# Second attention of a transformer kernel: score and maxima passes of even and odd heads on two row groups of TensorE

## The chip, the cores and the metric

One NeuronCore of a Trainium2 chip runs the whole program. The metric is the device time of one execution in microseconds (us); of the kernel before, three runs are at hand. Everything said of single instructions comes from one more, profiled execution.

## What is computed

The reference is a chain of four blocks over x of 32 sequences x 512 tokens x 256 channels in float32: a bucketed local attention with an MLP, a mixture of experts (8 experts, the best 2, with a capacity), a second, dense attention, and the experts again. Only the second attention is touched. Cut to what matters:

```python
B, S, D = x.shape                      # 32, 512, 256; x is normalized over D before
Q = (x @ Wq + bq).reshape(B, S, H, Hd) # 16 heads of 16
K = (x @ Wk + bk).reshape(B, S, H, Hd)
V = (x @ Wv + bv).reshape(B, S, H, Hd)
scores = jnp.einsum('bqhd,bkhd->bhqk', Q, K) * Hd ** -0.5
scores = scores + slopes[h] * (k - q)  # a linear bias, one slope for each head
attn = softmax(scores)
out = jnp.einsum('bhqk,bkhd->bqhd', attn, V).reshape(B, S, D) @ Wo + bo
```

## The kernel before

The program runs four phases one after the other; `phase_alibi` (line 1237 on) is the second attention. It works on one sequence in a *period*, and its stages are pipelined over sequences: in period i the stage F (normalize, transpose, q and k projections) works on sequence i+2, S (v projection, row maxima of the scores) on i+1, A (scores, exp, products with v) on i, O (output projection, second normalization, router logits) on i-1, C (ranks of the router) on i-2. Periods run from -2 to 33; the stages A and S are both at work in the 31 periods 0 to 30. A loop instruction holds two periods.

A period has 32 *units*. For each engine the order of work is written out by hand: in unit u TensorE (PE) runs two score matmuls, in odd units then a product with v, then the unit's maxima matmuls, then at most one *other job* of the table `MISC`. The other jobs are v (2), cum, n (4), mT (2), tT (2), nT (2), qk (4), y (2), zT (2) and logit; 11 stand in even and 11 in odd units. All engines keep to this order and wait for each other on semaphores, one pair (`full`, `free`) for each PSUM bank.

- **Scores** (L1657): for a head and a block of 128 keys, a float32r matmul of 103 rows with 512 columns into bank 0 or 1. ScalarE (ACT) takes exp of it (L1444) into `pr`. Two in each unit.
- **Maxima** (L1670): for a head and a block of 128 queries the same scores the other way round, 102 rows, into banks 2, 3 and 4 in turn; VectorE (DVE) reduces each bank to one maximum (L1506, 512 elements for each of 128 partitions) into `nm`. 64 in a period, spread by `max_jobs`: 3 in two units over the first 8 and the last 3 units, 48 over the 21 between.
- **Products** (L1584): four heads on four groups of 32 columns of the array, bank 5.
- **Other jobs**: banks 6 and 7 in turn. A job may start only when the job two before it has been read out. q and k are split into a high and a low part: after the qk matmuls (L1619) ACT writes the high part (L1465) and DVE then the low part (L1516), which frees the bank. The n jobs (transposes L1623) are read by DVE (L1540, L1542), the mT jobs (maxima transposed, L1606) by ACT.

The rows of a score matmul are three blocks of 16 for even heads (q high x k high, q high x k low, q low x k high), the same three for odd heads, and 6 rows for the bias, and row 102 for the maximum. `KS` holds two heads in one pair slot, and `QS` holds zeros in the rows of the other parity; both are set to zero once by memsets (L1387, L1388, L1481, L1482). `stack_half` fills them by 12 DMAs for each half of the heads, `m_row` (L1325) writes the maxima.

The code around the change:

```python
JM = Turns([(job, 6 + n % 2) for n, (_, job, _) in enumerate(MISC)])
JS = Turns([(("s", n), 2 + n % 3) for n in range(2 * UNITS)])
```

Of the kernel before, what the change touches and what calls it, by code (L numbers as in the profile page):

```python
# [1236 lines left out]
def phase_alibi(nc, ctx, used, a, d, out):  # L1237
# [8 lines left out]

    ROWS = STACK + 6
    MISC = [(2, ("v", 0), "S"), (3, ("v", 1), "S"), (4, "cum", "C"), (5, ("n", 0), "O"), (6, ("n", 1), "O"), (7, ("n", 2), "O"),
# [4 lines left out]
    AT = {job: u for u, job, _ in MISC}  # L1253
    JM = Turns([(job, 6 + n % 2) for n, (_, job, _) in enumerate(MISC)])
    JS = Turns([(("s", n), 2 + n % 3) for n in range(2 * UNITS)])
    JA = Turns([(("st", n), n % 2) for n in range(2 * UNITS)])
    JO = Turns([(("o", g), 5) for g in range(NG)])

    def max_jobs(u):


        first, last, jobs = 8, 3, NH * TT
        rest = UNITS - first - last

        def before(v):
            busy = min(v, first) + max(0, v - (UNITS - last))
            return 3 * busy // 2 + (jobs - 3 * (first + last) // 2) * min(max(0, v - first), rest) // rest

        done = (before(u), before(u + 1))
        return range(*done)  # L1270

    def sb(name, shape, dt=F32):
        return ctx.enter_context(nc.sbuf_tensor("b_" + name, shape, dt))

    bank, full, free = banks(nc, ctx, used, "b")
    outputs = bank[5]

# [13 lines left out]
    parts = [sb(f"parts{n}", [P, 2, T], F32R) for n in range(2)]  # L1291
    QS, KS = ([sb(f"{n}{p}", [P, heads, T], F32R) for p in range(2)] for n, heads in (("QS", NH), ("KS", NPAIR)))
    VP = [sb(f"VP{p}", [P, TT, NH, 2 * HD]) for p in range(2)]
# [29 lines left out]
    def m_row(sp, f, buf, s):  # L1323

        sp.dma_start(QS[buf][ROWS:ROWS + 1, 8 * f:8 * f + 8, :].bitcast(F32), mT[f][:, :].bitcast(F32)).then_inc(m_in[f], 16)  # L1325

    @block.sync
    def _(sp):
        load_all(sp, S["weights"], loads)
        sp.dma_start(x[:], rows(d["x1"], 0)).then_inc(S["x_in"], 16)  # L1330
        sp.wait_ge(S["casts"], 64)

        def period(i, p, on_now):
# [20 lines left out]
            if "F" in on_now:  # L1354
                after(sp, stacked[1], 16 * HALF_DMAS * (i + 2))
                apart(sp, S["sp_passed"])
                for m in range(4):
                    sp.wait_ge(free[JM.bank(("qk", m))], JM.drained(n, ("qk", m)))
                    apart(sp, S["sp_passed"])
                    sp.dma_start(bounce["qk"[m // 2]][:, (m % 2) * P:(m % 2 + 1) * P, :].rearrange("s p n -> p s n"),  # L1360
                                 parts[m % 2][:].bitcast(F32)).then_inc(bounced[m % 2], 16)
                for k in range(2):
                    sp.wait_ge(bounced[k], 32 * (i + 3))
                    apart(sp, S["sp_passed"])
                after(sp, S["pv_done"], NG * TT * i + 8)
# [18 lines left out]
    def _(pool):  # L1384
        V = nc.gpsimd
        V.memset(half[:], -0.5)
        V.memset(QS[1][:].bitcast(F32), 0.0)  # L1387
        V.memset(KS[1][:].bitcast(F32), 0.0)  # L1388
        V.memset(VP[1][:], 0.0).then_inc(S["zeroed"], 1)
        pool.wait_ge(S["zeroed"], 2)  # L1390
        for p in range(2):
            pool.dma_start(KS[p][STACK:ROWS + 1, :, :], a["c_alibi_k"]).then_inc(S["casts"], 16)
            pool.dma_start(QS[p][STACK:ROWS, :, :], a["c_alibi_q"]).then_inc(S["casts"], 16)
        chain_f = Chain(S["poolF_own"], pool, 1, S["pool_passed"])
# [25 lines left out]
    def _(act):  # L1420
# [9 lines left out]
        def copy_group(s, g):  # L1430
            act.wait_ge(S["pv_done"], TT * (NG * s + g + 1))
            A.activation(oT[:, g, :], outputs[:], ACT.Copy).then_inc(free[5], 1)  # L1432

        def period(i, p, on_now):
            n = i + 2
            for u in range(UNITS):
# [8 lines left out]
                if u == AT["mT", 1] and "A" in on_now:  # L1445
                    after(act, m_in[1], 16 * i)
                    copy(n, ("mT", 1), mT[1][:, :], NH // 2)
# [18 lines left out]
                if u == AT["mT", 0] and "S" in on_now:  # L1466
                    after(act, m_in[0], 16 * (i + 1))
                    copy(n, ("mT", 0), mT[0][:, :], NH // 2)
# [7 lines left out]
    def _(dve):  # L1476
# [19 lines left out]
        def period(i, p, on_now):  # L1496
            n = i + 2
            for u in range(UNITS):
                for k in max_jobs(u) if "S" in on_now else ():
                    if k == 0 and "A" in on_now:  # L1500
                        dve.wait_ge(full[JM.bank(("mT", 0))], JM.turn(n - 1, ("mT", 0)))
                    if k == 32 and "A" in on_now:
                        dve.wait_ge(full[JM.bank(("mT", 1))], JM.turn(n, ("mT", 1)))
                    at, h, t = JS.bank(("s", k)), k // TT, k % TT
# [63 lines left out]
    def _(pe):  # L1568
# [5 lines left out]
        def products(i, p, slot):  # L1574
# [6 lines left out]
            if kt == 0:  # L1581
                pe.wait_ge(free[5], JO.turn(i, ("o", g)))
            for s in range(HG):
# [10 lines left out]
        def extra(i, p, job):  # L1594
# [6 lines left out]
            elif kind == "mT":  # L1601
                s, last = (i + 1, 31) if k == 0 else (i, 63)
                for q in (last - 1, last):
# [16 lines left out]
            elif kind == "n":  # L1620
                pe.wait_ge(free[5], JO.drained(i - 1, ("o", NG - 1)))
                for g in range(NG):
# [18 lines left out]
            if kind not in ("cum", "logit"):  # L1641
                ins.then_inc(full[JM.bank(job)], 1)

        def period(i, p, on_now):
            n = i + 2
            todo = {u: (job, stage) for u, job, stage in MISC}
            for u in range(UNITS):
                g, kt, e = u // 8, u % 8 // 2, u % 2
                if "A" in on_now:
                    if u % 16 == 0:  # L1650
                        pe.wait_ge(m_in[u // 16], 16 * (i + 1))
                        if u == 16:
                            pe.wait_ge(stacked[1], 16 * HALF_DMAS * (i + 1))
                    for s in range(2):
                        k = JA.bank(("st", 2 * u + s))
                        pe.wait_ge(free[k], JA.turn(i, ("st", 2 * u + s)))
                        M.matmul(bank[k][:], KS[p][0:ROWS + 1, 2 * g + e, kt * P:(kt + 1) * P],  # L1657
                                 QS[p][0:ROWS + 1, HG * g + 2 * e + s, :], start=True, stop=True).then_inc(full[k], 1)
                if u % 2 == 1:
# [4 lines left out]

                for k in max_jobs(u) if "S" in on_now else ():
                    at, h, t = JS.bank(("s", k)), k // TT, k % TT
                    if k % 32 == 0:
                        pe.wait_ge(stacked[k // 32], 16 * HALF_DMAS * (i + 2))
                    pe.wait_ge(free[at], JS.turn(i + 1, ("s", k)))
                    M.matmul(bank[at][:], QS[1 - p][0:ROWS, h, t * P:(t + 1) * P], KS[1 - p][0:ROWS, h // 2, :],  # L1670
                             start=True, stop=True).then_inc(full[at], 1)
                if u in todo:
# [28 lines left out]
def shape_constants():  # L1701
# [76 lines left out]
```

## Time and profile before

| what | value |
|---|---|
| median of 3 runs | 6547.37 us (6526.88 to 6548.58) |
| the profiled execution's own time | 6541.32 us |
| its span | 6539.5 us |
| PE busy | 6049.3 us, 93% |
| DVE busy | 3825.4 us, 58% |
| ACT busy | 2778.2 us, 42% |
| mean granted clock of TensorE | 0.953 |

The span is 1.8 us under the profiled execution's time, and that time is 6 us under the median. Busy time is the union of instructions in flight. The end of a matmul is modelled, so that PE shows as busy even where it streams nothing; how far apart two instructions start says more. The second attention covers about 3386 to 6116 us of the span.

### The profile page before, as it was taken

To read this page: it belongs to the slowest core of one execution; us is meant where nothing else is said; L and a number is where in the kernel's file an instruction comes from. 1 tells how busy PE (TensorE), PEld (TensorE's weight loads), DVE (VectorE), ACT (ScalarE), POOL (GpSimd) and SP (SyncE) were. 2 spreads that over 40 slices of the span, in tenths; PEclk is the share of its full clock that TensorE was granted. 3 is DMA by queue.
4 is the path that set the end of the run, shared out by engine and by line. 5 is a ranking of instruction groups with operands and counts; after the bars stand their busy time and mean duration, and the time that the engine had idled before them with its cause. 6 is when DMAs were issued, how large, how long until landed. Compare 5 with 4: busy or idle time off the path is not lost. (4 is left out here: it accounts for less than half of the span.)

```text
span 6539.5 us, 116089 instructions
## 1 busy us (share of the span) xinstructions
PE 6049.3 (93%) x34560; PEld 3886.2 (59%) x34560; DVE 3825.4 (58%) x12571; ACT 2778.2 (42%) x5345; POOL 1645.6 (25%) x1492
## 2 busy tenths in 40 slices
PE   4899999999999999987978999999999999999699
PEld 2566666666666666657964555555555555554598
DVE  4555555555555555534546777777777777775354
ACT  1333344433333344323323555555555555555233
POOL 1122222222222222223541122222222222221355
PEclk7999999999999999998988999999999999999799
DMA  8554445544444455305655545455544444442255
GB/s 204 109 103 105 103 105 111 111 100 102 95 93 87 90 98 98 66 23 128 150 116 96 96 98 98 98 98 99 97 97 92 86 85 85 85 85 49 66 108 89
DMA packets 480244, 638.35 MB, mean 98 GB/s; under 512 B 59694, under 2 KB 301764, under 8 KB 479655
## 3 DMA queue, kind: packets, MB, share of 16 engines
q1 hardware_dynamic: 418048, 562.49, 42.4%
q0 software_dynamic: 61632, 68.47, 6.1%
q8 instruction: 339, 5.55, 0.4%
q14 instruction: 225, 1.84, 0.1%
HBM read 342.27 MB, written 320.34 MB: 101 GB/s over the span
## 5 line engine op out<-in xcount | busy, mean ns | idle before, releaser
L1506 DVE TENSOR_REDUCE b_nm<-b_bank 128x1 f32<-128x512 f32 x2048 | 1295.2, 682 | 471.5 <-PE b_bank L1670 447.8
L1444 ACT ACTIVATE b_pr<-b_bank 128x512 f32<-128x512 f32 x2048 | 1109.6, 595 | 722.7 <-PE b_bank L1657 709.3
L727 DVE CUSTOM_DVE_ANT_0 l_bank<-l_bank,l_mask_q 128x192 f32<-128x192 f32 x2048 | 680.4, 384 | 808.0 <-PE l_bank L862 735.6
L1657 PE MATMUL b_bank<-b_QS,b_KS 103*128 103x512 f32 x2048 | 861.1, 486 | 28.2 <-issue 16.3
L1670 PE MATMUL b_bank<-b_KS,b_QS 102*128 102x512 f32 x2048 | 775.7, 451 | 75.9 <-DVE b_nm L1506 50.1
L635 ACT ACTIVATE l_pr<-l_bank 128x384 f32<-128x384 f32 (+2 forms) x1280 | 531.7, 425 | 634.6 <-PE l_bank L837 625.0
L1670 PEld LDWEIGHTS b_bank<-b_KS,b_QS 102*128 102x128 f32 x2048 | 368.5, 195 | 669.7 <-issue 453.4
L1584 PE MATMUL b_bank<-b_pr,b_VP 128*32 128x512 f32 x4096 | 581.2, 641 | 0.2 <-ACT b_oT L1432 0.2
L1657 PEld LDWEIGHTS b_bank<-b_QS,b_KS 103*128 103x128 f32 x2048 | 379.7, 197 | 255.2 <-ACT b_pr L1444 139.6
L837 PE MATMUL l_bank<-l_QS,l_KS 97*128 97x384 f32 (+2 forms) x1280 | 524.8, 417 | 0.0
L939 PE MATMUL l_bank<-l_nT,l_w 128*128 128x512 f32 x1024 | 493.4, 604 | 28.5 <-ACT l_mT L623 21.9
L872 PE MATMUL l_bank<-l_w,l_parts 128*128 128x256 f32 x2048 | 478.6, 379 | 0.0
L872 PEld LDWEIGHTS l_bank<-l_w,l_parts 128*128 128x128 f32 x2048 | 389.1, 190 | 148.5 <-issue 107.1
L623 ACT ACTIVATE l_parts<-l_bank,l_bf 128x512 f32<-128x512 f32 x256 | 175.9, 687 | 701.8 <-PE l_bank L939 701.8
L862 PE MATMUL l_bank<-l_KS,l_QS 96*128 96x192 f32 x2048 | 424.1, 309 | 46.2 <-DVE l_nm L727 24.2
L835 PE MATMUL l_bank<-l_mask_k,l_identb 128*128 128x384 bf16 (+2 forms) x1280 | 389.3, 304 | 57.8 <-ACT l_pr L635 21.2
L862 PEld LDWEIGHTS l_bank<-l_KS,l_QS 96*128 96x128 f32 x2048 | 322.9, 196 | 146.7 <-issue 80.8
L1229 PE MATMUL e__bank<-e_w2p,e_h 128*128 128x256 f32 x3072 | 384.4, 285 | 0.7 <-DVE e_h L1171 0.7
L1215 PE MATMUL e__bank<-e_xT,e_w1p 128*128 128x512 f32 x1536 | 365.3, 394 | 11.7 <-DVE e_xT L1160 11.7
L1229 PEld LDWEIGHTS e__bank<-e_w2p,e_h 128*128 128x128 f32 x3072 | 372.7, 192 | 1.3 <-DVE e_h L1171 1.1
L281 POOL DMA_INDIRECT d_queue<-b_z,b_idx x256 | 253.0, 988 | 459.2 <-DVE b_idx L245 375.7
L1215 PEld LDWEIGHTS e__bank<-e_xT,e_w1p 128*128 128x128 f32 x1536 | 287.7, 190 | 70.0 <-issue 12.5
(229 smaller groups left out, 8814.3 us busy)
## 6 DMA issues: line engine op xcount, KB each, us to landing
l_QS<-d_q_parts SPq DMA_DIRECT2D x384, 128.0 KB, 7.2
l_KS<-d_k_parts SPq DMA_DIRECT2D x384, 128.0 KB, 7.7
b_QS<-d_q_parts SPq DMA_DIRECT2D x384, 128.0 KB, 6.8
b_KS<-d_k_parts SPq DMA_DIRECT2D x384, 128.0 KB, 7.3
e_x<-d_queue SPq DMA_DIRECT2D x64, 520.0 KB, 4.5
d_q_parts<-l_parts SPq DMA_DIRECT2D x64, 512.0 KB, 2.7
d_k_parts<-l_parts SPq DMA_DIRECT2D x64, 512.0 KB, 2.7
d_q_parts<-b_parts SPq DMA_DIRECT2D x64, 512.0 KB, 2.7
```

The source lines that it names most:

```text
L635: A.activation(pr[0:nk, slot % 2, 2 * e:2 * e + 2, 0:nq], bank[e][0:nk, 0:2 * nq].rearrange("p (h q) -> p h q", h=2), ACT.Exp).then_inc(fr ...
L727: ins = V.tensor_tensor_reduce(of_head, of_head, mask_q[:], 1.0, -3e38, ALU.add, ALU.max, nm[:, t, 2 * hp + e:2 * hp + e + 1])
L837: M.matmul(to, KS[p][0:STACK + 1, hp, kt * P:kt * P + nk], QS[p][0:STACK + 1, 2 * hp:2 * hp + 2, q0:q1], start=False, stop=True).then_inc( ...
L862: ins = M.matmul(bank[at][:, e * QW:(e + 1) * QW], QS[p][0:STACK, 2 * hp + e, t * P:(t + 1) * P], KS[p][0:STACK, hp, t * P:t * P + QW], st ...
L872: ins = M.matmul(bank[5 + q][:, t % 2 * C:(t % 2 + 1) * C], G[m % 4][:, t * P:(t + 1) * P], w2[:, m, :], start=m == 0 and t % 2 == 0, stop ...
L1215: ins = M.matmul(bank[k][:], w1[at][:, wp, c, m * P:(m + 1) * P], xT[:, xp, c, :], start=(c, wp, xp) == parts[0], stop=(c, wp, xp) == part ...
L1229: ins = M.matmul(bank[k][:, t % 2 * C:(t % 2 + 1) * C], h[:, hp, m, t * P:(t + 1) * P], w2[at][:, wp, m, :], start=(m, hp, wp) == parts[0] ...
L1444: A.activation(pr[:, slot % 2, 2 * (u % 2) + s, :], bank[k][:], ACT.Exp).then_inc(free[k], 1)
L1506: V.tensor_reduce(nm[:, t, h:h + 1], bank[at][:], AX.X, ALU.max, negate=True).then_inc(free[at], 1)
L1584: ins = M.matmul(outputs[32 * s:32 * s + 32, :], VP[p][:, kt, HG * g + s, :], pr[:, slot % 2, s, :], start=kt == 0, stop=kt == TT - 1)
L1657: M.matmul(bank[k][:], KS[p][0:ROWS + 1, 2 * g + e, kt * P:(kt + 1) * P], QS[p][0:ROWS + 1, HG * g + 2 * e + s, :], start=True, stop=True) ...
L1670: M.matmul(bank[at][:], QS[1 - p][0:ROWS, h, t * P:(t + 1) * P], KS[1 - p][0:ROWS, h // 2, :], start=True, stop=True).then_inc(full[at], 1)
```

## The change

- Even heads take partitions 0 to 52 of `QS` and `KS`, odd heads 64 to 116: three blocks of 16, four bias rows, one row for the maximum. A score matmul has 53 rows, a maxima matmul 52. `QS` shrinks from 16 to 8 slots. The four big memsets go, eight DMAs (four before) bring the bias rows, `m_row` sends two DMAs instead of one.
- In each unit the order is: score of the even head, maximum of an odd head, score of the odd head, maximum of the even head; a second pair of maxima, where the unit has one, follows. All this comes before the product with v.
- A pair of maxima goes to two neighbouring banks, (2, 3) or (4, 5) in turn, and one DVE instruction reduces both (1024 elements for each partition, two results). There are 32 pairs in a period: none in units 0, 4 and 29, two in units 14, 21 and 28, one in each other unit.
- Products go to bank 6. All other jobs go to bank 7, so that each waits until the one before it has been read out.

```diff
-    JM = Turns([(job, 6 + n % 2) for n, (_, job, _) in enumerate(MISC)])
-    JS = Turns([(("s", n), 2 + n % 3) for n in range(2 * UNITS)])
+    FIRST = (0, P // 2)
+    BIAS, ROWS = 3 * HD, 3 * HD + 4
+    JM = Turns([(job, 7) for _, job, _ in MISC])
+    JS = Turns([(("s", n), 2 + 2 * (n % 2)) for n in range(NPAIR * TT)])
     JA = Turns([(("st", n), n % 2) for n in range(2 * UNITS)])
-    JO = Turns([(("o", g), 5) for g in range(NG)])
+    JO = Turns([(("o", g), 6) for g in range(NG)])
...
-        V.memset(QS[1][:].bitcast(F32), 0.0)
-        V.memset(KS[1][:].bitcast(F32), 0.0)
...
-                    V.tensor_reduce(nm[:, t, h:h + 1], bank[at][:], AX.X, ALU.max, negate=True).then_inc(free[at], 1)
+                    V.tensor_reduce(nm[:, k % TT, to:to + 5:4], both[at][:], AX.X, ALU.max, negate=True).then_inc(free[at], 1)
...
+        def score(i, p, u, s):
+            hp, kt, k = 2 * (u // 8) + u % 2, u % 8 // 2, JA.bank(("st", 2 * u + s))
+            pe.wait_ge(free[k], JA.turn(i, ("st", 2 * u + s)))
+            M.matmul(bank[k][:], of_parity(KS[p], s, ROWS + 1)[:, hp, kt * P:(kt + 1) * P], of_parity(QS[p], s, ROWS + 1)[:, hp, :],
+                     start=True, stop=True).then_inc(full[k], 1)
+
+        def maximum(i, p, k, e):
+            hp, t, at = k // TT, k % TT, JS.bank(("s", k))
+            if e == 1:
+                if k % 16 == 0:
+                    pe.wait_ge(stacked[k // 16], 16 * HALF_DMAS * (i + 1))
+                pe.wait_ge(free[at], JS.turn(i, ("s", k)))
+            ins = M.matmul(both[at][:, e, :], of_parity(QS[p], e, ROWS)[:, hp, t * P:(t + 1) * P], of_parity(KS[p], e, ROWS)[:, hp, :],
+                           start=True, stop=True)
+            if e == 0:
+                ins.then_inc(full[at], 1)
...
+                todo_max = [(k, 1 - s) for k in max_jobs(u) for s in range(2)] if "S" in on_now else []
+                for s in range(2):
+                    if "A" in on_now:
+                        score(i, p, u, s)
+                    for k, e in todo_max[s:len(todo_max) if s else 1]:
+                        maximum(i + 1, 1 - p, k, e)
```

## Rows read from the trace of the kernel before

**Rows 1.** Busy time by stretch (PE, PEld, DVE, ACT, POOL), clock, DMA: two periods

```profile
4389.80:4471.00 81.20, 75.58 (x383) 41.03 (x383) 59.77 (x145) 43.04 (x81) 17.73 (x17) 1.00 0.50 99
4471.00:4552.30 81.30, 78.77 (x381) 42.49 (x381) 56.86 (x131) 43.04 (x81) 17.68 (x17) 0.95 0.51 98
```

**Rows 2.** Timeline of PE over a period: start, length, instruction, count, idle before

```profile
4389.98 0.64 PE L1657 MATMUL b_bank<-b_QS,b_KS 103*128 103x512 f32 x2
...
4400.35 0.82 PE L1657 MATMUL b_bank<-b_QS,b_KS 103*128 103x512 f32 x2
...
4410.16 0.73 PE L1657 MATMUL b_bank<-b_QS,b_KS 103*128 103x512 f32 x2
...
4422.34 1.88 PE L1619 MATMUL b_bank<-b_tT,b_wqk 128*128 128x512 f32 x4
...
4443.97 0.60 PE L1606 MATMUL b_bank<-b_ident,b_nm 128*8 128x128 f32 x4
...
4456.76 0.60 PE L160 MATMUL b_bank<-b_ident,b_z 128*128 128x128 f32 x4
...
4471.02 0.72 PE L1657 MATMUL b_bank<-b_QS,b_KS 103*128 103x512 f32 x2 [2.38 <-issue]
```

**Rows 3.** Waits from 4000 to 5500 us: in total, times, longest

```profile
PEld b_bank L1670 <- DVE b_nm L1506: 80.1, 155, 1.6
```

**Rows 4.** Timeline of PE, units 9, 27 and 28

```profile
4411.82 0.49 PE L1670 MATMUL b_bank<-b_KS,b_QS 102*128 102x512 f32 x1
...
4457.11 0.71 PE L1657 MATMUL b_bank<-b_QS,b_KS 103*128 103x512 f32 x2
4457.76 1.06 PE L1584 MATMUL b_bank<-b_pr,b_VP 128*32 128x512 f32 x8
4458.75 0.73 PE L1670 MATMUL b_bank<-b_KS,b_QS 102*128 102x512 f32 x2
4459.32 0.60 PE L160 MATMUL b_bank<-b_ident,b_z 128*128 128x128 f32 x4
```

**Rows 5.** Timeline of PE in the first attention: mask and score matmuls

```profile
1515.07 0.33 PE L835 MATMUL l_bank<-l_mask_k,l_identb 128*128 128x384 bf16 x1
1515.10 0.47 PE L837 MATMUL l_bank<-l_QS,l_KS 97*128 97x384 f32 x1
...
1519.21 0.24 PE L835 MATMUL l_bank<-l_mask_k,l_identb 64*64 64x128 bf16 x1
1519.38 0.27 PE L837 MATMUL l_bank<-l_QS,l_KS 97*64 97x128 f32 x1
```

**Rows 6.** Timeline of DVE: the last reader of the first qk job

```profile
4425.04 0.75 DVE L1516 SCALAR_TENSOR_TENSOR b_parts<-b_bank,b_bqk,b_parts 128x512 fp32r<-128x512 f32 x1 [1.45 <-ACT b_parts L1465]
```

**Rows 7.** Timelines of PE and DVE: job mT1, and the reader of job n2

```profile
4409.81 0.60 PE L1606 MATMUL b_bank<-b_ident,b_nm 128*8 128x128 f32 x4
...
4411.89 0.42 DVE L1542 TENSOR_TENSOR b_on<-b_bank,b_sums 128x256 f32<-128x256 f32 x1
```

**Rows 8.** Timeline of PE in the last periods: scores of odd units, no maxima

```profile
6003.63 1.28 PE L1657 MATMUL b_bank<-b_QS,b_KS 103*128 103x512 f32 x2 [0.32 <-ACT b_pr L1444]
...
6008.25 1.28 PE L1657 MATMUL b_bank<-b_QS,b_KS 103*128 103x512 f32 x2 [0.32 <-ACT b_pr L1444]
...
6040.39 0.99 PE L1657 MATMUL b_bank<-b_QS,b_KS 103*128 103x512 f32 x2 [0.51 <-ACT b_pr L1444]
...
6043.55 0.99 PE L1657 MATMUL b_bank<-b_QS,b_KS 103*128 103x512 f32 x2 [0.51 <-ACT b_pr L1444]
```

**Rows 9.** Timeline of DVE: seven reductions in a row

```profile
4453.89 4.27 DVE L1506 TENSOR_REDUCE b_nm<-b_bank 128x1 f32<-128x512 f32 x7
```

**Rows 10.** Start of the phase (SP, DVE timelines), and DMA issue: KB, us to landing

```profile
3393.01 0.47 SPq L1330 DMA_DIRECT2D b_x<-d_x  x1
...
3402.49 1.41 DVE L138 BATCH_NORM_STATS2 b_stF<-b_x 128x6 f32<-128x256 f32 x4
...
b_x<-d_x SPq DMA_DIRECT2D x32, 512.0 KB, 6.1
```

More of the change, by code:

```diff
@@ L362, in stack_half, with stack_pairs @@
             sp.dma_start(KS[to:to + HD, 4 * half:4 * half + 4, kcol:kcol + T].bitcast(F32), by_head["k"][k, half, e]).then_inc(sem, 16)
+def stack_pairs(sp, QS, KS, half, bounce, sem):
+    by_head = {k: v.rearrange("s (f a e d) n -> s f e d a n", f=2, e=2, d=HD) for k, v in bounce.items()}
+    for blk, (q, k) in enumerate(((0, 0), (0, 1), (1, 0))):
+        for e in range(2):
+            to = P // 2 * e + HD * blk
+            for dst, name, part in ((QS, "q", q), (KS, "k", k)):
+                sp.dma_start(dst[to:to + HD, 4 * half:4 * half + 4, :].bitcast(F32), by_head[name][part, half, e]).then_inc(sem, 16)
 HALF_DMAS = 12
@@ L1253, in phase_alibi @@
     AT = {job: u for u, job, _ in MISC}
-    JM = Turns([(job, 6 + n % 2) for n, (_, job, _) in enumerate(MISC)])
-    JS = Turns([(("s", n), 2 + n % 3) for n in range(2 * UNITS)])
+    JM = Turns([(job, 7) for _, job, _ in MISC])
+    JS = Turns([(("s", n), 2 + 2 * (n % 2)) for n in range(NPAIR * TT)])
     JA = Turns([(("st", n), n % 2) for n in range(2 * UNITS)])
-    JO = Turns([(("o", g), 5) for g in range(NG)])
+    JO = Turns([(("o", g), 6) for g in range(NG)])
     def max_jobs(u):
-        first, last, jobs = 8, 3, NH * TT
+        first, last, jobs = 8, 3, NPAIR * TT
         rest = UNITS - first - last
@@ L1266, in before, with column, of_parity @@
             busy = min(v, first) + max(0, v - (UNITS - last))
-            return 3 * busy // 2 + (jobs - 3 * (first + last) // 2) * min(max(0, v - first), rest) // rest
-        done = (before(u), before(u + 1))
-        return range(*done)
+            return 3 * busy // 4 + (jobs - 3 * (first + last) // 4) * min(max(0, v - first), rest) // rest
+        return range(before(u), before(u + 1))
+    def column(hp, e):
+        return 8 * (hp // 4) + 4 * e + hp % 4
+    def of_parity(stack, e, rows):
+        return stack[FIRST[e]:FIRST[e] + rows]
     def sb(name, shape, dt=F32):
         return ctx.enter_context(nc.sbuf_tensor("b_" + name, shape, dt))
-    bank, full, free = banks(nc, ctx, used, "b")
-    outputs = bank[5]
+    both = {n: ctx.enter_context(nc.psum_tensor(f"b_bank{n}", [P, 2, 512], F32)) for n in (2, 4)}
+    bank = {n: ctx.enter_context(nc.psum_tensor(f"b_bank{n}", [P, 512], F32)) for n in (0, 1, 6, 7)}
+    full, free = ([semaphore(nc, used, f"b_{what}{n}") for n in range(8)] for what in ("full", "free"))
+    outputs = bank[6]
     ident = sb("ident", [P, P])
@@ L1291, in phase_alibi @@
     parts = [sb(f"parts{n}", [P, 2, T], F32R) for n in range(2)]
-    QS, KS = ([sb(f"{n}{p}", [P, heads, T], F32R) for p in range(2)] for n, heads in (("QS", NH), ("KS", NPAIR)))
+    QS, KS = ([sb(f"{n}{p}", [P, NPAIR, T], F32R) for p in range(2)] for n in ("QS", "KS"))
     VP = [sb(f"VP{p}", [P, TT, NH, 2 * HD]) for p in range(2)]
@@ L1323, in m_row @@
     def m_row(sp, f, buf, s):
-        sp.dma_start(QS[buf][ROWS:ROWS + 1, 8 * f:8 * f + 8, :].bitcast(F32), mT[f][:, :].bitcast(F32)).then_inc(m_in[f], 16)
+        for e in range(2):
+            at = FIRST[e] + ROWS
+            sp.dma_start(QS[buf][at:at + 1, 4 * f:4 * f + 4, :].bitcast(F32), mT[f][4 * e:4 * e + 4, :].bitcast(F32)).then_inc(m_in[f], 16)
     @block.sync
@@ L1391, in _ @@
         for p in range(2):
-            pool.dma_start(KS[p][STACK:ROWS + 1, :, :], a["c_alibi_k"]).then_inc(S["casts"], 16)
-            pool.dma_start(QS[p][STACK:ROWS, :, :], a["c_alibi_q"]).then_inc(S["casts"], 16)
+            for e in range(2):
+                k0 = FIRST[e] + BIAS
+                pool.dma_start(KS[p][k0:k0 + 5, :, :], a["c_alibi_k"][e]).then_inc(S["casts"], 16)
+                pool.dma_start(QS[p][k0:k0 + 4, :, :], a["c_alibi_q"][e]).then_inc(S["casts"], 16)
         chain_f = Chain(S["poolF_own"], pool, 1, S["pool_passed"])
@@ L1431, in copy_group @@
             act.wait_ge(S["pv_done"], TT * (NG * s + g + 1))
-            A.activation(oT[:, g, :], outputs[:], ACT.Copy).then_inc(free[5], 1)
+            A.activation(oT[:, g, :], outputs[:], ACT.Copy).then_inc(free[6], 1)
         def period(i, p, on_now):
@@ L1445, in period @@
                 if u == AT["mT", 1] and "A" in on_now:
-                    after(act, m_in[1], 16 * i)
+                    after(act, m_in[1], 32 * i)
                     copy(n, ("mT", 1), mT[1][:, :], NH // 2)
@@ L1466, in period @@
                 if u == AT["mT", 0] and "S" in on_now:
-                    after(act, m_in[0], 16 * (i + 1))
+                    after(act, m_in[0], 32 * (i + 1))
                     copy(n, ("mT", 0), mT[0][:, :], NH // 2)
@@ L1501, in period @@
                         dve.wait_ge(full[JM.bank(("mT", 0))], JM.turn(n - 1, ("mT", 0)))
-                    if k == 32 and "A" in on_now:
+                    if k == 16 and "A" in on_now:
                         dve.wait_ge(full[JM.bank(("mT", 1))], JM.turn(n, ("mT", 1)))
-                    at, h, t = JS.bank(("s", k)), k // TT, k % TT
+                    at, to = JS.bank(("s", k)), column(k // TT, 0)
                     dve.wait_ge(full[at], JS.turn(i + 1, ("s", k)))
-                    V.tensor_reduce(nm[:, t, h:h + 1], bank[at][:], AX.X, ALU.max, negate=True).then_inc(free[at], 1)
+                    V.tensor_reduce(nm[:, k % TT, to:to + 5:4], both[at][:], AX.X, ALU.max, negate=True).then_inc(free[at], 1)
                 if "F" in on_now:
@@ L1581, in products @@
             if kt == 0:
-                pe.wait_ge(free[5], JO.turn(i, ("o", g)))
+                pe.wait_ge(free[6], JO.turn(i, ("o", g)))
             for s in range(HG):
@@ L1601, in extra @@
             elif kind == "mT":
-                s, last = (i + 1, 31) if k == 0 else (i, 63)
+                s, last = (i + 1, 15) if k == 0 else (i, 31)
                 for q in (last - 1, last):
@@ L1620, in extra @@
             elif kind == "n":
-                pe.wait_ge(free[5], JO.drained(i - 1, ("o", NG - 1)))
+                pe.wait_ge(free[6], JO.drained(i - 1, ("o", NG - 1)))
                 for g in range(NG):
@@ L1647, in period @@
             for u in range(UNITS):
-                g, kt, e = u // 8, u % 8 // 2, u % 2
                 if "A" in on_now:
                     if u % 16 == 0:
-                        pe.wait_ge(m_in[u // 16], 16 * (i + 1))
+                        pe.wait_ge(m_in[u // 16], 32 * (i + 1))
                         if u == 16:
                             pe.wait_ge(stacked[1], 16 * HALF_DMAS * (i + 1))
[L1654 to L1658, printed above, removed]
+                todo_max = [(k, 1 - s) for k in max_jobs(u) for s in range(2)] if "S" in on_now else []
[4 more added lines that the diff above has]
+                        maximum(i + 1, 1 - p, k, e)
                 if u % 2 == 1:
@@ L1663, in period @@
                         products(i - 1, 1 - p, NG * TT - 1)
[L1665 to L1671, printed above, removed]
                 if u in todo:
```

19 lines of the change are left out of this document (6 added, 13 removed).

## The prediction

> **What bounds the kernel now.** I read the busy time by stretch first. In a period of 81.2 us DVE is busy for 59.8 us, ACT for 43.0 and PE for 75.6 [rows 1]. PE's figure is too high, as a matmul's tail counts: two matmuls of 512 columns last 0.73 us together and one 0.49 [rows 4], so that a second one costs 0.24. In the waits over 1500 us (18.4 periods) PE's weight loads for the maxima wait 80 us for DVE [rows 3], 4.4 us a period. So none of the three is the bound throughout: PE's hand-written order is, with DVE as the bound in two stretches. The second attention runs at this pace in 31 periods; what changes elsewhere is small.
>
> The timeline of PE then gives the stretches of a period [rows 2]: unit 0 to unit 4 takes 10.4 us, unit 4 to unit 9 9.8, unit 9 to the first qk job 12.2, from there to job mT0 (unit 20) 21.6, to zT0 (unit 26) 12.8, and to the end 11.7 (PE falls idle at 4468.6, since 2.38 of idle time end at 4471.02; that gap, once in a loop of two periods, stays). The sum is 78.5 us without the gap.
>
> **What the change removes.** In a pair block four matmuls (two scores, two maxima) take 0.96 us now. If two row groups stream side by side they take 0.48. Is that so? No row here shows two row groups at once. The nearest is the product with v: eight float32 passes on four column groups last 1.06 us [rows 4], where four passes over the whole array last 1.88 (the qk job of [rows 2]), so column groups overlap fully. I take 0.24 for a pair, and for the bound from the other side 0.48 (no overlap). The Trainium skill, page "TensorE: Matmul & The Clock Gate", section "Part 3: Packing small matmuls", has 3.07 times for four row groups rather than 4; by it a pair would take 0.31, the 32 pairs of blocks' 64 slots 4.5 us more, and the sum below up to 140 us more if all of that lay on the path.
>
> DVE: seven reductions last 4.27 us [rows 9], 0.60 a piece, of which 512 elements are some 0.53. One over two banks then comes to 1.13 instead of 1.20, 2.2 us a period less. The four memsets at the start go too. DVE's first statistics start at 3402.49, and x, issued at 3393.01 for 0.47 us with 6.1 us to landing, is there at 3399.6 [rows 10]: 2.9 us less, once. The eight bias DMAs go out from POOL in the time that its memsets took. The second `m_row` DMA costs SP's queue about 0.7 us beside at least five units before the row is read: nothing. Without that cover it would delay unit 0 by 0.7.
>
> **What it adds: mode switches.** A product (column groups) between scores and maxima (whole array) costs extra. Scores to product is 0.65 us where two matmuls stream for 0.48; product to maxima is 0.99, where its stream is some 0.8 [rows 4]. That is about 0.2 for each switch. Scores on half the rows become a mode of their own. A 64-row matmul of 128 columns is followed by a 128-row one after 0.17 us, where a 384-column one between equal modes is followed after 0.03 [rows 5]; so 0.14 at least, and 0.2 is what I take. Now a product's two switches are all. Afterwards each of 11 jobs in even units has two more, each of 11 in odd units one more: 33 a period, 6.6 us. Bounds: 0, if the drain falls into waits, and 0.2 each.
>
> **What it adds: one bank for the other jobs.** The first qk job starts at 4422.34 [rows 2]; DVE, which follows ACT as its reader, ends at 4425.79 [rows 6], 3.45 after the start. The next job may not start sooner than 3.5. On PE qk streams 1.7, then a switch, a pair block and a switch: 2.6. PE stalls 0.9 in the even units 14, 16, 18 and 20. At unit 14, with two pairs, 0.7 of it; but then unit 15's maxima wait for DVE, which was held up behind the qk part, and they stand ahead of a score now: 0.5 more.
>
> Now the stretches:
> - Units 0 to 4: six maxima slots of 0.24 go (1.4), three switches come (0.6), some of the waits on DVE go (0.3): 9.3 us.
> - Unit 4 to 9: DVE's router work lies here, and job mT1 now starts at 4409.81 while DVE reads job n2 until 4412.31 [rows 7], 11.96 after unit 4's start. On one bank mT1 must wait for that. DVE starts its chain 1.0 sooner, as maxima stand ahead of the product, and saves 0.2; n0, which must wait until DVE has read cum, costs 0.7. So mT1 starts at 11.5, and unit 9 comes 0.6 later: 12.1 us, 2.3 more.
> - Unit 9 to qk0: 12 maxima slots go (2.9), six switches come (1.2), waits on DVE go (0.8): 9.7.
> - qk0 to mT0: 6.4, 7.0, 7.0 and 3.5 us from job pair to job pair: 23.9, 2.3 more.
> - mT0 to zT0: DVE bounds it. Seven reductions over two banks save 0.5, and about 1.2 in which DVE waited for PE: 11.1.
> - To the end: 9 slots go (2.2), four switches come (0.8), and ACT takes over: two units without maxima and jobs take 3.16 us by the loop of scores and exp [rows 8], so units 28, 30 and 31 give back 1.3: 11.6.
>
> The sum is 77.7 instead of 78.5: 0.8 less a period, 25 us over 31, and 3 at the start.
>
> **The clock.** It stands at 1.00 of full (2.4 GHz) in one period and at 0.95 in the next [rows 1], which begins after the idle gap [rows 2]. In the last periods the array does only scores and products. There it ran at 1.2 GHz from one odd unit to the next in 4.62 us with just 0.32 of wait, and later at 2.4 in 3.16 [rows 8]. So light work without a gap can stay at the lower level, 1.46 for each us. The change makes PE's work lighter in this sense: half the slots are gone, and it stands idle for 2.6 us ahead of mT1 (more than the gap now) and 0.9 in each qk unit. No row shows the clock under this load. Between nothing and 13 us more at 1.2 GHz (from the logit job to unit 2, and unit 5 to 10) I take 8, times 0.46 is 3.7, of which a third hides behind DVE: 2.5 us a period. The lower bound is 0, the upper 6.
>
> **Sum.** Minus 0.8 plus 2.5 is 1.7 us a period, 53 us over 31, less 3: plus 50. The profiled execution took 6541.3 us (span 6539.5 and 1.8 around it), 6 under the median; so 6591, and against the median 6597.
>
> **The rivals.**
> - The clock holds. For it: PE was at 2.4 GHz through whole periods [rows 1]. Against it: rows 8. Then 6541 minus 28, plus 6: 6519. Chance 0.24.
> - The switches hide, on the other side of my forecast: if PE drains for nothing where it goes on to wait for a bank anyway, and a 64-row mode costs as little as 0.1, half of the 6.6 us comes back, 3.3 a period or 102 us: 6417. It decides where a switch costs under about 0.1 with the clock held. For it: rows 5 show a drain of tiny matmuls only. Chance 0.17.
> - The row groups don't overlap (the change doesn't do what it says): 64 slots of 0.24 come back, 15.4 us, a third of it outside waits for DVE and banks, 5 a period: 6519 plus 158, 6677. Chance 0.12; rows 4 speak against it.
> - Gains and stalls cancel: 6547, 0.07.
>
> **How the numbers follow.** My forecast has 0.40 and its own range is 6560 to 6680, by the bounds of the clock. A measurement of this kernel tells about 0.5% from no change, so faster is below 6515, slower above 6580. Faster: all of the second rival, 0.4 of the first, a little of the last: 0.29. Same: the rest of the first, the last, 0.2 of the forecast: 0.29. Slower: 0.42. The range of 6440 to 6690 leaves out 0.08 on each side.
>
> **What would show it.** After the change PE's timeline should have a maximum start within 0.05 us of a score of the other parity, scores 0.24 apart; if they start 0.24 after one another, the third rival holds. Job mT1 should start right after DVE's read of n2, some 21 us after unit 0; the job after each qk 3.5 us after it. Reductions of 1024 elements should last 1.2 us. The granted clock over a steady period should be 0.85 to 0.9 where it is 0.95 to 1.00 now. I am wrong if the clock is no lower, if a job after unit 9 shows no delay against its block (switches free), or if the waits for bank 7 aren't there.

## The result, and the profile after

The changed kernel takes 6727.8 us (median of 4 runs, 6724.5 to 6736.2), against 6547.1 for the kernel before: ratio 1.0285, 95% interval 1.0263 to 1.0307, so 181 us slower. The prediction said slower by 50, and its range ended at 6690. The page of the changed kernel, its span, busy time, clock in 40 slices and three groups of section 5:

```profile
span 6734.4 us, 114115 instructions
...
PE 5908.5 (88%) x34560; PEld 3555.8 (53%) x34560; DVE 3763.6 (56%) x11545; ACT 2797.8 (42%) x5345; POOL 1636.1 (24%) x1494
...
PEclk7999999999999999989959888888888888888799
...
L1524 DVE TENSOR_REDUCE b_nm<-b_bank 128x2 f32<-128x1024 f32 x1024 | 1231.8, 1220 | 432.2 <-PE b_bank L1676 416.9
...
L1666 PE MATMUL b_bank<-b_QS,b_KS 53*128 53x512 f32 x2048 | 878.3, 519 | 89.3 <-ACT b_pr L1464 59.4
L1676 PE MATMUL b_bank<-b_KS,b_QS 52*128 52x512 f32 x2048 | 801.8, 512 | 71.4 <-DVE b_nm L1524 47.2
```

PE and DVE are both busy for less time, and the kernel is longer: the time lies in waits and in the clock, whose digits fall from 9 to 8 over the whole second attention. Two periods of it, in the columns of [rows 1]:

```profile
4457.79:4545.21 87.42, 72.73 (x388) 30.98 (x384) 57.24 (x107) 43.85 (x82) 17.67 (x17) 0.89 0.47 92
4545.21:4632.70 87.49, 74.39 (x385) 31.93 (x386) 56.83 (x105) 44.63 (x84) 17.67 (x17) 0.87 0.47 91
```

A period is 87.4 us instead of 81.2, and the clock 0.87 to 0.89 instead of 0.95 to 1.00. PE's timeline of the same kernel:

```profile
4415.04 0.49 PE L1666 MATMUL b_bank<-b_QS,b_KS 53*128 53x512 f32 x1
4415.04 0.73 PE L1676 MATMUL b_bank<-b_KS,b_QS 52*128 52x512 f32 x2
4415.38 0.40 PE L1666 MATMUL b_bank<-b_QS,b_KS 53*128 53x512 f32 x1
4417.07 1.97 PE L1651 MATMUL b_bank<-b_wo,b_nT 128*128 128x256 f32 x8 [1.29 <-DVE b_parts L1534]
...
4431.63 0.60 PE L1624 MATMUL b_bank<-b_ident,b_nm 128*8 128x128 f32 x4 [1.14 <-DVE b_parts L1534]
...
4438.81 0.79 PE L1666 MATMUL b_bank<-b_QS,b_KS 53*128 53x512 f32 x1
...
4439.41 0.62 PE L1666 MATMUL b_bank<-b_QS,b_KS 53*128 53x512 f32 x1
...
4479.48 1.01 PE L1624 MATMUL b_bank<-b_ident,b_nm 128*8 128x128 f32 x4 [2.50 <-DVE b_on L1560]
4480.42 0.79 PE L1666 MATMUL b_bank<-b_QS,b_KS 53*128 53x512 f32 x1
...
4481.57 1.93 PE L1602 MATMUL b_bank<-b_pr,b_VP 128*32 128x512 f32 x8
```

Score and maximum start together (4415.04 and 4415.04): the row groups overlap. But the next pair comes 0.34 us later, not 0.24, and 0.60 later at 1.2 GHz (4438.81, 4439.41). Ahead of job y0 and of job mT0 PE stands idle for bank 7 until DVE has read the qk job before them, and ahead of mT1 for 2.50 us until DVE has read n2. After that wait the clock is down: a product takes 1.93 us where [rows 4] have 1.06. DVE at that place:

```profile
4475.45 1.22 DVE L1524 TENSOR_REDUCE b_nm<-b_bank 128x2 f32<-128x1024 f32 x1
...
4478.67 0.42 DVE L1560 TENSOR_TENSOR b_on<-b_bank,b_sums 128x256 f32<-128x256 f32 x1
4479.01 1.22 DVE L1524 TENSOR_REDUCE b_nm<-b_bank 128x2 f32<-128x1024 f32 x1
```

And the waits from 4000 to 5500 us (17.1 periods: in total, times, longest):

```profile
PE b_bank L1624 <- DVE b_on L1560: 42.7, 17, 2.6
...
PEld b_bank L1676 <- DVE b_nm L1524: 41.1, 52, 1.2
...
PE b_bank L1651 <- DVE b_parts L1534: 39.0, 34, 1.3
```

The wait of the maxima's weight loads for DVE fell from 80.1 us [rows 3] to 41.1; two new waits for the one job bank take 42.7 and 39.0 in its place.

### The profile page after: what moved, and what is told of

Read it like the earlier page. It is cut to its first block and busy times, and to the rows that moved or that the text cites. A ratio compares the mean times of both kernels' runs of the same rounds, so it can differ in the third digit from the quotient of the medians.

```text
span 6734.4 us, 114115 instructions
## 1 busy us (share of the span) xinstructions
PE 5908.5 (88%) x34560; PEld 3555.8 (53%) x34560; DVE 3763.6 (56%) x11545; ACT 2797.8 (42%) x5345; POOL 1636.1 (24%) x1494
## 5 line engine op out<-in xcount | busy, mean ns | idle before, releaser
L1524 DVE TENSOR_REDUCE b_nm<-b_bank 128x2 f32<-128x1024 f32 x1024 | 1231.8, 1220 | 432.2 <-PE b_bank L1676 416.9
L1666 PE MATMUL b_bank<-b_QS,b_KS 53*128 53x512 f32 x2048 | 878.3, 519 | 89.3 <-ACT b_pr L1464 59.4
L1676 PE MATMUL b_bank<-b_KS,b_QS 52*128 52x512 f32 x2048 | 801.8, 512 | 71.4 <-DVE b_nm L1524 47.2
L1666 PEld LDWEIGHTS b_bank<-b_QS,b_KS 53*128 53x128 f32 x2048 | 360.3, 211 | 651.3 <-issue 399.6
L1602 PE MATMUL b_bank<-b_pr,b_VP 128*32 128x512 f32 x4096 | 663.0, 725 | 2.2
L1676 PEld LDWEIGHTS b_bank<-b_KS,b_QS 52*128 52x128 f32 x2048 | 340.1, 210 | 127.6 <-DVE b_nm L1524 88.2
L872 PEld LDWEIGHTS l_bank<-l_KS,l_QS 96*128 96x128 f32 x2048 | 323.2, 196 | 148.1 <-issue 81.2
L1225 PE MATMUL e__bank<-e_xT,e_w1p 128*128 128x512 f32 x1536 | 364.4, 393 | 11.9 <-DVE e_xT L1170 11.9
L1225 PEld LDWEIGHTS e__bank<-e_xT,e_w1p 128*128 128x128 f32 x1536 | 287.0, 190 | 70.1 <-issue 12.7
```

The lines of the kernel that those rows point to most:

```text
L872: ins = M.matmul(bank[at][:, e * QW:(e + 1) * QW], QS[p][0:STACK, 2 * hp + e, t * P:(t + 1) * P], KS[p][0:STACK, hp, t * P:t * P + QW], st ...
L1225: ins = M.matmul(bank[k][:], w1[at][:, wp, c, m * P:(m + 1) * P], xT[:, xp, c, :], start=(c, wp, xp) == parts[0], stop=(c, wp, xp) == part ...
L1524: V.tensor_reduce(nm[:, k % TT, to:to + 5:4], both[at][:], AX.X, ALU.max, negate=True).then_inc(free[at], 1)
L1602: ins = M.matmul(outputs[32 * s:32 * s + 32, :], VP[p][:, kt, HG * g + s, :], pr[:, slot % 2, s, :], start=kt == 0, stop=kt == TT - 1)
L1666: M.matmul(bank[k][:], of_parity(KS[p], s, ROWS + 1)[:, hp, kt * P:(kt + 1) * P], of_parity(QS[p], s, ROWS + 1)[:, hp, :], start=True, sto ...
L1676: ins = M.matmul(both[at][:, e, :], of_parity(QS[p], e, ROWS)[:, hp, t * P:(t + 1) * P], of_parity(KS[p], e, ROWS)[:, hp, :], start=True, ...
```

## The experiments

Each was timed beside the kernel before on the same chip (6532 to 6533 us); ratios are to that, with 95% intervals. The table shows where the time goes: the mean distance on PE's timeline from the start of one job to that of the next, over the periods between 4300 and 4900 us. "Clock" is the granted clock between 4000 and 5200 us.

| kernel | logit to v0 | to cum | to mT1 | to qk0 | to mT0 | to zT0 | to logit | sum | clock |
|---|---|---|---|---|---|---|---|---|---|
| before | 12.9 | 6.4 | 8.5 | 12.7 | 21.6 | 12.8 | 6.6 | 81.5 | 0.96 |
| changed | 12.4 | 6.5 | 11.5 | 12.9 | 24.8 | 13.0 | 6.4 | 87.5 | 0.87 |
| 1 one job bank | 12.1 | 6.8 | 13.7 | 12.4 | 25.1 | 11.8 | 6.6 | 88.5 | 0.96 |
| 4 full rows | 12.6 | 6.6 | 11.9 | 12.5 | 25.7 | 11.4 | 6.2 | 86.9 | 0.95 |
| 5 row groups alone | 14.8 | 7.6 | 9.5 | 12.1 | 24.2 | 16.2 | 8.8 | 93.2 | 0.81 |
| 6 order alone | 12.5 | 6.3 | 7.7 | 12.8 | 22.3 | 13.0 | 6.2 | 80.7 | 0.97 |
| 8 run 4, product first | 13.1 | 7.0 | 13.9 | 12.6 | 25.1 | 11.3 | 6.3 | 89.3 | 0.94 |
| 9 groups, one matmul more | 15.9 | 8.6 | 9.5 | 12.5 | 24.3 | 16.7 | 8.6 | 96.1 | 0.87 |

**1. One job bank alone**, in the kernel before:

```diff
-JM = Turns([(job, 6 + n % 2) for n, (_, job, _) in enumerate(MISC)])
+JM = Turns([(job, 7) for _, job, _ in MISC])
```

> The kernel before with one change: all other jobs on bank 7, so that each waits until the one before it is read out. Theory 1 (the single bank is the main loss): job mT1 waits for DVE's read of n2 (some 2.3 us a period), each of four even units waits 0.9 us behind a qk job, 5 to 6 us a period in all, with 1 more where the clock falls in those gaps: 6547 plus 31 times 5.5, about 6715. Theory 2 (the row groups are the main loss, by mode switches and a lower clock; banks are a small matter): within 1 us a period, 6550 to 6580, clock over 0.94.

Measured: 6763.4 us, 1.0348 (1.0319 to 1.0378), at an unchanged clock, above the 6715 of the first theory. The smallest edit of the change costs more than the whole change. Its waits, from 4000 to 5500 us:

```profile
PE b_bank L1606 <- DVE b_on L1542: 44.7, 17, 2.8
...
PE b_bank L1633 <- DVE b_parts L1516: 25.8, 34, 1.1
PE b_bank L1606 <- DVE b_parts L1516: 15.0, 17, 1.0
```

85 us in 17 periods is 5.0 a period; the whole 230 us over 31 periods is 7.4. The table puts 5.1 of it ahead of mT1 and 3.5 ahead of mT0.

**2. The change without its bank plan**: row groups and new order kept; single maxima in banks 2 to 4, each with its own DVE operation, and two job banks.

```diff
-JM = Turns([(job, 7) for _, job, _ in MISC])
-JS = Turns([(("s", n), 2 + 2 * (n % 2)) for n in range(NPAIR * TT)])
+JM = Turns([(job, 6 + n % 2) for n, (_, job, _) in enumerate(MISC)])
+JS = Turns([(("s", n), 2 + n % 3) for n in range(2 * NPAIR * TT)])
```

> The changed kernel with its row groups, its order and its layout, but each maximum in a bank of its own (2, 3, 4 in turn) with a DVE instruction of its own, products in bank 5 and other jobs in 6 and 7 in turn. Theory 1 (single bank the main loss): 6727 less about 5 us a period, 6560 to 6590, the waits ahead of mT1 and behind the qk jobs gone, clock 0.93 or more. Theory 2 (row groups the main loss): 6650 to 6720, three dips of the clock in each period as now.

Measured: 6769.8 us, 1.0364 (1.0334 to 1.0394). The waits at the job bank are gone (8.1 us ahead of mT1, 21.8 ahead of mT0), and the kernel is no faster, above the ranges of both theories: with two job banks the row groups and the new order lose as much, at a clock of 0.83. Two windows of this kernel over the same work, from job zT0 to the logit job:

```profile
4363.17:4371.66 8.49, 8.21 (x38) 3.57 (x37) 4.78 (x8) 5.13 (x10) 0.00 (x0) 0.65 0.53 133
4454.53:4460.63 6.10, 5.75 (x39) 2.57 (x37) 4.81 (x8) 4.91 (x10) 0.00 (x0) 1.00 0.62 129
```

The work is the same and the clock differs. At 0.65, 70% of 8.49 us are at 1.2 GHz, 5.9; they cost 2.39, so 0.40 for each.

**3. The change with the product ahead of the maxima**, as before (`maximum` called behind `products`).

> The changed kernel, but the order of before: two scores, then the product, then the pair of maxima. Scores then no longer stand behind a maximum that waits for DVE, but each of 11 odd units with a job has one more mode switch of 0.2 and DVE gets its maxima 1 us later. Theory 1 (order is a small matter): 6727 plus 0 to 3 us a period, 6730 to 6820. Theory 3 (the order blocks scores and is what costs): faster than 6727 by 2 us a period or more, 6660.

Measured: 6908.3 us, 1.0570 (1.0541 to 1.0600); the way to mT1 grows to 14.9. The new order is worth 180 us here, more than either theory allowed.

**4. The change on full rows**: layout, constants and whole-array matmuls of before; order, reduction over two banks and the one job bank as changed.

```diff
-M.matmul(bank[k][:], of_parity(KS[p], s, ROWS + 1)[:, hp, kt * P:(kt + 1) * P], of_parity(QS[p], s, ROWS + 1)[:, hp, :],
+M.matmul(bank[k][:], KS[p][0:ROWS + 1, hp, kt * P:(kt + 1) * P], QS[p][0:ROWS + 1, 2 * hp + s, :],
```

> The changed kernel (its order, its pair reductions, its one bank for other jobs), but with the layout and full-height matmuls of before (103 and 102 rows over the whole array, 0.24 apart), so no row groups and no mode switches for them. Theory 1: a block of four matmuls takes 0.96 again where it takes 0.67 now, 33 switches of 0.2 go (6.6 us), and the clock holds better: 6680 to 6720, no slower than the changed kernel, clock 0.93. Theory 2 (row groups the main loss): 6560 to 6600. Rival (the pairing is worth its 64 slots and only the bank hurts): slower than the changed kernel, 6780 or more.

Measured: 6694.6 us, 1.0259 (1.0213 to 1.0304), clock 0.95. With the one job bank in place the row groups add only 0.3% (1.0285), and the intervals overlap. But the clock falls from 0.95 to 0.87, and the two kernels have the same order, banks and reductions: here the row groups lower it. What they change is where the time lies. From mT0 to zT0, first this kernel, then two periods of the changed one:

```profile
4427.84:4439.15 11.31, 10.90 (x54) 5.23 (x55) 10.67 (x19) 6.90 (x13) 1.27 (x2) 1.00 0.84 137
```

```profile
4431.63:4444.52 12.89, 11.30 (x55) 3.68 (x55) 10.77 (x19) 6.92 (x13) 1.27 (x2) 0.74 0.87 139
5129.87:5140.33 10.46, 8.69 (x55) 3.03 (x55) 10.31 (x19) 6.54 (x13) 1.27 (x2) 1.00 0.83 139
```

The changed kernel mostly runs the stretch at 0.74 and takes 1.6 us more than run 4. Now and then it holds full clock there, and then it takes 10.46 us, less than run 4 and less than the 11.1 that the prediction gave it. So the lower clock costs it 2.4 us in this stretch; 2 × 0.26 × 12.89 is 6.7 us at 1.2 GHz, 0.36 for each.

**5. Row groups alone**: the kernel of run 2 with the order of before.

> Row groups and nothing else: the layout of the changed kernel, but the order of before (two scores, product, maxima), one bank and one DVE instruction for each maximum, products in bank 5, other jobs in 6 and 7. A pair costs 0.34 in the trace of the changed kernel, so a unit's four matmuls take 0.67 instead of 0.96 (9.3 us a period less) and mode switches come (44 of 0.2, 8.8 more). Theory 1 (bank and order cost, the groups come out even but for the clock): 6540 to 6640, clock 0.88 to 0.92. Theory 2 (the groups themselves cost 200 us): 6700 or more, with the loss in the stretches where PE is the bound.

Measured: 6919.7 us, 1.0590 (1.0556 to 1.0623). 387 us are lost against the kernel before, 12.4 a period. What differs is the layout of scores and maxima, and with it where the maxima stand: in pairs, none, two or four in a unit, where the kernel before has one to three. PE's waits for DVE's reads of them grow too, from 1.4 us a period (26.3 in 18.4) to 4.2 (66.9 in 16.1); first the kernel before, then this one:

```profile
PE b_bank L1670 <- DVE b_nm L1506: 26.3, 40, 1.2
```

```profile
PE b_bank L1677 <- DVE b_nm L1525: 66.9, 82, 1.3
```

No run has pairs in three single banks on full rows, so their part in the loss isn't told apart. In pairs of banks, on full rows, they leave the clock at 0.95 and 0.94 (runs 4 and 8). The windows of run 5 from zT0 to the logit job in three periods, and from mT0 to zT0 in two:

```profile
4898.39:4904.59 6.20, 5.94 (x38) 2.56 (x37) 4.96 (x9) 4.27 (x9) 0.00 (x0) 1.00 0.77 132
4717.03:4724.64 7.61, 7.34 (x37) 2.99 (x37) 4.66 (x8) 4.19 (x9) 0.00 (x0) 0.79 0.65 158
4525.96:4536.38 10.42, 10.06 (x38) 3.73 (x37) 4.79 (x8) 4.49 (x9) 0.00 (x0) 0.50 0.44 109
4509.61:4525.96 16.35, 14.89 (x56) 5.55 (x55) 12.45 (x28) 8.48 (x17) 1.27 (x2) 0.68 0.84 125
4883.94:4898.39 14.45, 12.90 (x57) 4.70 (x55) 12.05 (x27) 8.29 (x17) 1.27 (x2) 0.88 0.81 127
```

The same work in 6.20, 7.61 and 10.42 us, at 1.00, 0.79 and 0.50: wholly at 1.2 GHz, each us there costs 0.40. From mT0 to zT0, where DVE has more of the work, it costs less: 1.90 for 7.0 us, 0.27. Over a period the clock of 0.81 means 35 us at 1.2 GHz (2 × 0.19 × 93.2), where the kernel before has 6.5 (2 × 0.04 × 81.5). 29 us more at these two prices are 8 to 12 us, most of the loss. The low clock follows a wait of 1.28 us for DVE, but then PE does not stand idle (no bracket with an idle time):

```profile
4514.19 0.49 PE L1677 MATMUL b_bank<-b_KS,b_QS 52*128 52x512 f32 x1 [1.28 <-DVE b_nm L1525]
...
4516.82 1.93 PE L1603 MATMUL b_bank<-b_pr,b_VP 128*32 128x512 f32 x8
...
4523.66 0.79 PE L1677 MATMUL b_bank<-b_KS,b_QS 52*128 52x512 f32 x2
4524.26 0.63 PE L1667 MATMUL b_bank<-b_QS,b_KS 53*128 53x512 f32 x2
4524.68 1.35 PE L1677 MATMUL b_bank<-b_KS,b_QS 52*128 52x512 f32 x2
4525.96 1.11 PE L160 MATMUL b_bank<-b_ident,b_z 128*128 128x128 f32 x4
```

At full clock the row groups do gain a little here (6.20 against 6.6) and lose elsewhere: the way to mT1 takes 9.5 at a clock of 1.00 in every period, against 8.5.

**6. The new order alone**, in the kernel before: maxima between and behind the scores, ahead of the product.

```diff
+todo_max = list(max_jobs(u)) if "S" in on_now else []
 for s in range(2):
     ...
+    for k in todo_max[s:len(todo_max) if s else 1]:
+        maximum(i, p, k)
```

> The kernel before with the order of the change: the maxima stand between and behind the two scores, ahead of the product; three single banks, two job banks, full rows. In the run with row groups and three single banks PE stood up to 2.1 us at a maximum that waited for DVE, with the product behind it. Theory 1 (that order with three banks is what hurt there): 2 to 5 us a period more, 6600 to 6690, the loss between mT1 and qk0 and between mT0 and zT0. Theory 2: no difference, 6530 to 6560, as PE would wait for DVE later anyway.

Measured: 6532.2 us, 0.9992 (0.9973 to 1.0010). No difference, though it is worth 180 and 93 us (runs 3 and 8) where there is one job bank. There 2.0 of the 2.4 us a period lie ahead of mT1 (13.9 against 11.9, runs 8 and 4), presumably since DVE gets to its reads of that bank sooner.

**7. Scores of 64 rows** in the changed kernel; the rows added hold zeros.

> The changed kernel with scores of 64 rows instead of 53 in each row group (the rest are zeros from the old memsets, same columns, same times in the array). If the granted clock follows only how long the array streams, nothing changes but the 3 us of memsets at the start: 6728 to 6740, clock 0.87 in a steady stretch. If it follows how many rows stream as well, the dips get shorter: clock 0.89 or more and 6660 to 6715.

Measured: 6712.1 us, 1.0271 (1.0234 to 1.0309), clock 0.88 against 0.87. The interval overlaps with the changed kernel's: more rows in the scores alone have no effect clear of noise. The time lies in the range given for an effect, the clock under its 0.89.

**8. Run 4 with the product ahead of the maxima.**

> The changed kernel on full rows as in the fourth run, but with the product ahead of the maxima as before. What is left of the change is the reduction over two banks and the single bank for other jobs. Against the kernel before with a single job bank (1.035) it tells what the pair reduction is worth, against the fourth run (1.026) what the order is worth. If the pair reduction is worth its 2.2 us a period: 1.025. If the gain of the fourth run came from the order: 1.035 and no less.

Measured: 6787.5 us, 1.0383 (1.0348 to 1.0418). Beside run 1 this is the reduction over two banks, with the maxima in pairs: 1.0383 against 1.0348, no gain. Beside run 4 it is the order alone: 93 us.

**9 to 11. One whole-array matmul more** in each unit, ahead of its first score and into the same bank, where the score overwrites it: in the kernels of run 5, before, and changed.

```diff
+if s == 0:
+    M.matmul(bank[k][:], KS[p][0:FIRST[1] + ROWS + 1, hp, kt * P:(kt + 1) * P], QS[p][0:FIRST[1] + ROWS + 1, hp, :],
+             start=True, stop=True)
 M.matmul(bank[k][:], of_parity(KS[p], s, ROWS + 1)...
```

> The kernel with the row groups alone (order of before, single maxima, two job banks; 1.059 of before, granted clock 0.81 in steady periods), with one more matmul in every unit ahead of its first score: 117 rows by 512 columns, into the same bank, overwritten by the score. That is 32 slots of 0.24 us more a period, 7.7 us, and up to 32 changes between whole array and row group (0.1 to 0.2 each). Theory (rows in use hold the clock): the granted clock comes back to 0.90 or more, and the period grows by less than the work added, 5 us or none at all: 1.02 to 1.08 of before. Rival (the stretches at 1.2 GHz come from the changes of mode and from idle time, not from the rows): the clock stays at 0.80 to 0.84, and 7.7 us at a clock of 0.81 plus the changes make 12 us or more a period: 1.11 or more.

> The kernel before with the same matmul more in every unit: 32 slots of 0.24 us, 7.7 us a period at 2.4 GHz, of which what lies beside waits for DVE costs nothing. This is the price of the added work where the clock is at 0.95 anyway. Theory and rival both: the clock stays at 0.95 to 1.00; 4 to 7 us a period, 1.02 to 1.04 of before.

> The changed kernel (1.0285, clock 0.87 in steady periods) with the same matmul more in every unit. Theory (rows in use hold the clock): the clock rises to 0.92 or more, and what this gives back pays for a good part of the work added: 1.02 to 1.045 of before. Rival (idle time at bank 7 sets the clock): it stays at 0.87, and the time is 1.05 or more.

Measured: 1.0704 (1.0661 to 1.0746) at a clock of 0.87 instead of 0.81; 1.0204 (1.0173 to 1.0235) at 0.97; 1.0461 (1.0426 to 1.0495) at 0.92 instead of 0.87. The added work costs the kernel before 2.0% at an unchanged clock, run 5 1.1% (1.0704 against 1.0590), and the changed kernel 1.8%; its 1.0461 lies just above the 1.045 of the theory, under the 1.05 of the rival. The clock rises in both kernels with row groups, as the theory had it and the rivals had not; but in run 9 it stays under the 0.90 expected, and the work does not pay for itself over a whole period. In single stretches it does. From mT0 to zT0 in run 9:

```profile
4451.22:4465.18 13.96, 12.13 (x63) 4.88 (x61) 12.07 (x27) 7.74 (x15) 1.27 (x2) 1.00 0.81 129
4636.52:4654.82 18.30, 16.48 (x62) 5.64 (x60) 12.19 (x27) 7.74 (x15) 1.27 (x2) 0.69 0.87 130
```

Where the clock holds, more matmuls take 13.96 us, 2.4 less than the 16.35 that run 5 needs in most periods for fewer. Where it does not, 18.30. So the clock, not the changes of mode, makes this stretch long. What makes it hold in one period and not in another is open. Nor do these runs tell which property of the added matmul raises the clock, as it brings more rows and more time of streaming at once, and run 7, with more rows alone (of zeros, in the scores), moved nothing clear of noise.

## Why the prediction was wrong

The direction was right, and so was the place of the waits for the job bank; the place and the amount of the lower clock and the slot of a pair were not. The prediction's stretches (ahead of the clock's 2.5 us) beside the changed kernel's period from 4457.79; the last includes the gap of 2.4:

| stretch | predicted | measured |
|---|---|---|
| unit 0 to 4 | 9.3 | 9.5 |
| 4 to 9 | 12.1 | 13.2 |
| 9 to qk0 | 9.7 | 11.9 |
| qk0 to mT0 | 23.9 | 24.8 |
| mT0 to zT0 | 11.1 | 13.0 |
| zT0 to the next unit 0 | 14.0 | 15.1 |
| sum | 80.1 | 87.4 |

- **The clock is the step that failed.** The prediction placed it from the logit job to unit 2 and from unit 5 to 10, 8 us more at 1.2 GHz, and took 2.5 for it. It falls in both places and also between mT0 and zT0, which the prediction had at full clock: a clock of 0.87 is 2 × 0.13 × 87.5, 22.8 us, 16 more than before. The period is 7.3 us over the table's sum, of which 2.5 were allowed for. The three stretches in which the clock is low (9 to qk0, mT0 to zT0, zT0 to the end) are together 5.2 over it, twice the 2.5. The amount of time at 1.2 GHz was half of what came, and a third of its cost was taken off as hidden. The price was not what failed: [rows 8] give 0.46 for each us of work at full clock, which is 0.32 for each us spent at 1.2 GHz; the prediction charged 0.46 for the latter, and 0.36 (the two periods under run 4) to 0.40 were measured. "No row shows the clock under this load" stood beside the term; with its upper bound of 6 the time comes to 6706 (3.5 more in 31 periods). The forecast's own range was said to follow the bounds of the clock, which give 6519 to 6706, but ended at 6680, and the whole range at 6690.
- **What the row groups were to gain** did not reach the time. The prediction let 6.5 us of slots go outside the DVE-bound stretch (1.4, 2.9 and 2.2) for 2.6 of switches. Run 4, which has all of the change but the row groups, takes 6694.6 at a clock of 0.95; with them it is 6727.8 at 0.87.
- **One bank for the jobs** was seen in the right places: mT1 21.7 us after unit 0 (some 21 said), behind a wait of 2.50 for DVE's read of n2. DVE's read of a qk job ends 3.49 us after the job's start (qk1 at 4413.13), as said; it waits for ACT and not for a reduction:

```profile
4415.87 0.75 DVE L1534 SCALAR_TENSOR_TENSOR b_parts<-b_bank,b_bqk,b_parts 128x512 fp32r<-128x512 f32 x1 [2.20 <-ACT b_parts L1485]
```

  The next job comes a little later than that read, 3.64, 3.94, 3.64 and 3.79 after the four qk jobs; why is open. Against the prediction that is 0.9 from qk0 to mT0, and 0.7 from unit 4 to mT1. The prediction had 4.6 a period for both places; run 1 shows that with the order of before it would have been 7.4.
- **A slot of 0.24** was wrong. Pairs come 0.34 apart; a pair ahead of a product or a job fell in with the sum, since the 0.2 of the switch was added there. Left are the 5 units with neither (0, 22, 24, 28 and 30), about 0.2 each, 1.0 us a period of PE's time, much of it beside waits. The Trainium skill, page "TensorE: Matmul & The Clock Gate", section "Part 3: Packing small matmuls", has 3.07 times for four row groups; the estimate from it was 0.31, and the trace, 0.34, is nearer to that than to 0.24. The overlap itself was right, so the third rival (6677) was near the time for a wrong reason.
- **A slip in a term**: PE falls idle at 4468.6, so the last stretch of before is 11.9 us and not 11.7. It lies in both sums and moves the forecast by nothing.
- **The switches** of 0.2 hold: a transposing job is followed by scores after 0.59 (zT0 at 4444.52, scores at 4445.11) where it was 0.36 before (4459.32 in [rows 4], scores at 4459.68).
- **The reduction over two banks** takes 1220 ns, as said, but what it saves DVE did not reach the time (run 8 against run 1).

In parts, each run to the next: one job bank 1.0348, with the reduction over two banks 1.0383, with the new order 1.0259, with the row groups 1.0285. The parts don't add: the row groups lose 5.9% where they are alone, and 0.3% where PE waits for the job bank anyway, presumably since time at 1.2 GHz then takes the place of waits (argued from runs 4 and 5, not tested by itself). None of the three parts tried alone in the kernel before (job bank, row groups, order) gained, so that kernel, or run 6 beside it, stays the fastest.

## What to carry to other kernels

Before a bank is taken from work that another engine reads late, list for each job when its last reader ends against when the next one starts; here the bank that paid for a wider reduction cost 3.5% and brought nothing. Where matmuls move to row groups, price the clock first: work out the time at 1.2 GHz and charge for each us of it what rows show (here 0.27 to 0.40 by stretch), and let the range reach to the bound when no row shows the clock under the new load. Undo the parts in combination, since two losses can hide each other.

## What was not expected of the hardware

- TensorE stayed at 1.2 GHz through stretches in which it issued matmuls of 52 and 53 rows, products and transposes without any idle time (run 5, 4516.82 to 4527.00), after a wait of 1.28 us; and adding whole-array matmuls raised the granted clock from 0.81 to 0.87 and from 0.87 to 0.92.
- The changed kernel ran the same stretch, with the same waits of 0.93 and 0.40 us for DVE in it, at a clock of 0.74 in one period and at 1.00 in another (12.89 and 10.46 us).
- Pairs of concurrent matmuls of 512 columns on two row groups followed one another at 0.34 us at 2.4 GHz and 0.60 at 1.2, where one on the whole array takes 0.24 at 2.4.
